# Reordering the opening of a four-layer graph kernel: VectorE's work, one low half moved between engines, and two chunks multiplied in plain fp32

### What is the reference?

```python
Xw = X @ Wv + bv                       # only its products with aw are used
sj = Xw @ aw[:d, 0];  si = Xw @ aw[d:, 0]
e = leaky_relu(sj[:, None, :] + si[:, :, None] + ab[0], 0.2)
alpha = A * exp(e)
transition = alpha / (sum(alpha, -1) + 1e-12)
H = 0
for k in range(3):                     # hop 0, hop 1, hop 2
    H = H + Xk @ Wk[k] + bk[k]
    Xk = transition @ Xk
x = layernorm(x + relu(H))             # x: (128, 64, 512) fp32, Wk: (3, 512, 512)
```

### What does the change do?

Hop 0's chunks 0 and 1 are multiplied for pairs 0 and 1 as plain fp32 matmuls of the loaded data, without waiting for the halves; the broadcast of the edge vectors comes after the first of them (chunk 0, pair 0). The halves of these chunks are still made, for the later pairs. The low half of hop 1's chunk 3 moves from GpSimd to VectorE, behind the first three edge weights. The three-row sum of the hop biases moves to the front of VectorE's work, and its load to ScalarE's queue. The edge product comes ahead of hop 0's last low half. The third transposed input, and what SP issues behind it, waits for the edge constant's matmul.

```diff
-        lows_dve = [(HOP0, c) for c in range(C)] + [(HOP2, c) for c in range(C)]
+        lows_dve = [(HOP0, c) for c in range(C)] + [(HOP1, C - 1)] + [(HOP2, c) for c in range(C)]
@@ sync
-            sp.dma_start(hop_row[:], bk0.rearrange("(o k) n -> o k n", o=1)).then_inc(s["hop_row_loaded"], 16)
             load_chunk(HOP1, C - 1)
             load(HOP2)
             load_chunk(EDGE, C - 1)
+            sp.wait_ge(s["rows_mm"], 3)
             load_xT(2)
@@ gpsimd
-            for c in range(C):
+            for c in range(C - 1):
                 low_chunk(HOP1, c)
@@ tensor
-                for c in range(C):
+                for c in range(HALF):
+                    for p in range(2):
+                        pe.wait_ge(s_xT_loaded[p], 16)
+                        wait_raw(pe, HOP0, c)
+                        mm(hop0_ps[p], xT_raw[:, p, c], raw[matrices[HOP0][1]][:, c, :], start=c == 0, stop=False)
+                        if c == p == 0:
+                            broadcast_edge_vectors()
+                for c in range(HALF, C):
                     wait_split(pe, HOP0, c)
                     for p in range(2):
-                        if p == 1 and c == 0:
-                            pe.wait_ge(s["x0T_lead"], 2)
-                        elif c == p:
-                            wait_x0T(p)
+                        wait_x0T(p)
                         rows_chunk(hop0_ps[p], p, w_hop0, c, stop=False)
...
-            broadcast_edge_vectors()
             first_hop0()
@@ scalar
+            act.dma_start(hop_row[:], bk0.rearrange("(o k) n -> o k n", o=1)).then_inc(s["hop_row_loaded"], 16)
             x0T_high(0)
             high_chunk(HOP0, 0)
-            high(feat(1, H)[:, 0:1], xT_raw[:, 1, 0:1], s_xT_loaded[1], 16, s["x0T_lead"])
-            high(feat(1, H)[:, 1:], xT_raw[:, 1, 1:], s_xT_loaded[1], 16, s["x0T_hi"])
+            x0T_high(1)
@@ vector
-            low(feat(1, L)[:, 0:1], xT_raw[:, 1, 0:1], feat(1, H)[:, 0:1], s["x0T_lead"], 1, s["x0T_lead"])
-            low(feat(1, L)[:, 1:], xT_raw[:, 1, 1:], feat(1, H)[:, 1:], s["x0T_hi"], 2, s["x0T_lo"])
-            for c in range(1, C):
+            dve.wait_ge(s["hop_row_loaded"], 16)
+            link(ve.tensor_tensor(hop_row[:, 0, :], hop_row[:, 0, :], hop_row[:, 1, :], ALU.add))
+            ve.tensor_tensor(hop_row[:, 0, :], hop_row[:, 0, :], hop_row[:, 2, :], ALU.add).then_inc(s["hop_row_sum"], 1)
+            x0T_low(1)
+            for c in range(1, C - 1):
                 low_chunk(HOP0, c)
             dve.wait_ge(s["rows_loaded"], 16 * 4)
             ve.tensor_tensor_reduce(out=edge_products[:], ...).then_inc(s["edge_sums"], 1)
+            low_chunk(HOP0, C - 1)
             dve.wait_ge(s["rows_mm"], 2)
             for c in range(C - 1):
                 edge_weight(c)
+            low_chunk(HOP1, C - 1)
             split_edge_weights(slice(0, C - 1))
-            dve.wait_ge(s["hop_row_loaded"], 16)
-            link(ve.tensor_tensor(hop_row[:, 0, :], hop_row[:, 0, :], hop_row[:, 1, :], ALU.add))
-            ve.tensor_tensor(hop_row[:, 0, :], hop_row[:, 0, :], hop_row[:, 2, :], ALU.add).then_inc(s["hop_row_sum"], 1)
             for c in range(C):
                 low_chunk(HOP2, c)
             edge_weight(C - 1)
```

More of the change, by code:

```diff
@@ L194, in build @@
             tables pool_const w_hi w_lo_dve w_lo_pool dve_setup ones_ready edge_weights
-            first_row_ready hop_row_sum edge_sums x0T_lead hop_row_loaded hop_bias_loaded rows_mm const_out
+            first_row_ready hop_row_sum edge_sums hop_row_loaded hop_bias_loaded rows_mm const_out
             set_mm set_hi set_out row_weights qk3_hi qk3_lo key_bias
```

### Where does the old version spend its time?

One profiled execution on the slowest core, in us unless ns is written; L12 is line 12 of the kernel. 1 busy time (PEld: TensorE's weight loads), 2 busy tenths in 40 slices (PEclk: granted clock), 3 DMA queues, 4 the chain that ended last, 5 costly groups with the idle time before them and its releaser, 6 DMA issues.

```text
span 295.5 us, 4752 instructions; the slowest of 8 cores (294.7 to 295.5 us)
## 1 busy us (share of the span) xinstructions
PE 286.6 (97%) x1680; PEld 252.2 (85%) x1680; DVE 194.1 (66%) x555; ACT 133.8 (45%) x288; POOL 83.8 (28%) x92
## 2 busy tenths in 40 slices
PE   8999999999999999999999999999999999999991
PEld 6778888888888888888888888898989898999990
DVE  4796777768677654765761343774658687787764
ACT  4451413333324636544432247456354635366573
POOL 3330021022121349844820037440104040311102
PEclk9999999999999999999999999999999999999998
DMA  6999998500400500514531000000000000000122
GB/s 169 323 329 149 217 231 172 158 3 22 121 0 2 122 22 1 143 42 102 143 97 47 0 0 2 0 2 1 0 2 1 2 0 2 0 2 37 71 74 107
DMA packets 14222, 21.57 MB, mean 73 GB/s; under 512 B 3428, under 2 KB 4212, under 8 KB 14198
## 3 DMA queue, kind: packets, MB, share of 16 engines
q1 hardware_dynamic: 14052, 21.16, 27.2%
q10 hardware_dynamic: 146, 0.10, 0.1%
HBM read 18.90 MB, written 2.10 MB: 71 GB/s over the span
## 4 chain that ended last, share of the span: by engine, by line
PE 89%; DVE 6%; DMA 2%; issue 1%; ACT 1%; SPq 1%
PE bank L454 57%; PE bank L681 8%; PE bank L580 7%; PE bank L469 6%; PE bank L656 4%; PE bank L448 2%; PE bank L703 2%; DMA raw<-in_L_gnn_Wk_dram 2%; DVE rw_row L1263 1%; DVE w_hop_edge_gcn L1122 1%; PE bank L545 1%; DVE w_hop_edge_gcn L1267 0%; DVE xs L1415 0%; PE bank L749 0%; PE bank L754 0%
## 5 line engine op out<-in xcount | busy, mean ns | idle before, releaser
L454 PE MATMUL bank<-w_hop_q_v_qk,featT 128*128 128x320 f32 (+1 forms) x288 | 57.8, 345 | 0.0
L454 PE MATMUL bank<-w_hop_edge_gcn,featT 128*128 128x256 f32 (+2 forms) x288 | 49.3, 323 | 0.5 <-DVE nodes L1122 0.4
L454 PEld LDWEIGHTS bank<-w_hop_q_v_qk,featT 128*128 128x128 f32 x288 | 45.4, 188 | 3.8
L454 PE MATMUL bank<-w_gcn_v,featT 128*128 128x512 f32 x192 | 47.4, 396 | 0.0
L454 PEld LDWEIGHTS bank<-w_hop_edge_gcn,featT 128*128 128x128 f32 x288 | 41.8, 190 | 5.5 <-issue 1.6
L402 POOL TENSOR_TENSOR cols<-cols 128x1 f32<-128x1 f32 x32 | 18.0, 565 | 95.2 <-DVE cols L1142 89.2
L454 PEld LDWEIGHTS bank<-w_gcn_v,featT 128*128 128x128 f32 x192 | 35.1, 188 | 6.8
L1122 DVE TENSOR_TENSOR featT<-bank,featT 128x512 fp32r<-128x512 f32 x32 | 22.0, 688 | 28.7 <-ACT featT L843 28.5
L843 ACT ACTIVATE nodes<-bank 128x512 fp32r<-128x512 f32 (+1 forms) x25 | 14.5, 579 | 44.6 <-DVE cols L1172 17.0
L860 ACT ACTIVATE xs<-xs,cols 128x512 f32<-128x512 f32 (+1 forms) x32 | 25.2, 801 | 19.7 <-DVE cols L1147 19.6
L394 POOL TENSOR_TENSOR w_hop_q_v_qk<-raw,w_hop_q_v_qk 128x512 fp32r<-128x512 f32 x12 | 15.7, 1325 | 36.3 <-ACT w_hop_q_v_qk L843 36.3
(11 more groups left out here) (138 smaller groups left out, 433.4 us busy)
## 6 DMA issues: line engine op xcount, KB each, us to landing
raw<-in_L_gnn_Wk_dram SPq DMA_DIRECT2D x12, 256.0 KB, 6.7
raw<-in_L_gnn_W_dram SPq DMA_DIRECT2D x12, 256.0 KB, 5.7
xT_raw<-in_xT_dram SPq DMA_DIRECT2D x8, 256.0 KB, 8.2
xs<-in_x_dram SPq DMA_DIRECT2D x8, 256.0 KB, 9.0
out_dram<-xs SPq DMA_DIRECT2D x7, 256.0 KB, 2.1
raw<-in_L_gnn_Wv_dram SPq DMA_DIRECT2D x4, 256.0 KB, 6.9
raw<-in_L_gnn_Wq_w_dram SPq DMA_DIRECT2D x4, 256.0 KB, 4.3
raw<-in_L_gnn_Wk_w_dram SPq DMA_DIRECT2D x4, 256.0 KB, 3.9
```

The lines of the kernel that those rows point to most:

```text
L454: last = mm(dst, featT[:, f % IN_FLIGHT, a, c, :], w[:, b, c, cols], start=c == 0 and i == 0, stop=stop and c == C - 1 and i == 2)
```

### What were the times without the change?

| | us |
|---|---|
| median of 3 runs (lowest, highest) | 298.06 (297.81, 316.47) |
| the profiled execution's own time | 297.26 |
| its span, slowest core (all cores 294.7 to 295.5) | 295.5 |
| PE busy / DVE busy / ACT busy / POOL busy | 286.6 / 194.1 / 133.8 / 83.8 |
| PE's idle time in the first 40 us that ends on another engine | 1.1 (L603), 0.6 (ACT w_hop_k), 0.4 (DVE nodes) |
| a plain fp32 128x512 matmul late in the kernel (L647, two records) | 1.0 |
| third transposed input: issue begins, ScalarE takes it up | 11.97, 20.27 |
| transposed inputs in the first 30 us: median from issue to landing | 8.3 |
| hop_row: issue begins | 8.12 |

### Faster or slower?

Run time stayed within half a per cent, down by 0.38%.

The changed kernel took 297.08 us (median of 16 executions, 296.27 to 317.15). Executions that ran some 6% or more longer, with one or both dies at a lower granted clock wherever it is on record, are left out of every ratio and mean here: three of these 16, and seven of the 16 of the kernel before beside them, whose median over all is 299.55. Over the rest the ratio to the kernel before is 0.9962, 95% interval 0.9946 to 0.9977. On 298.06 that is 1.1 us less, within 0.7 to 1.6. The first set of runs behind the experiments holds 29 more executions of the kernel before, with a mean of 297.76; the changed kernel's 13 have a mean of 297.00. By those the gain is 0.8 us.

What follows compares the result with a forecast made beforehand. The start of pair 1's hop 2, set by VectorE in the opening, was taken to bound the kernel. VectorE's low halves about 1.5 us sooner and TensorE at hop 2 near 20.2 give pair 1 1.0 us: 297.0 us, range 295.7 to 298.5.

Steps and rivals of the forecast that it cites:

- The prediction's frame: From 24.56 us on TensorE is hardly ever idle, so the end moves with the start of pair 1's hop-2 product.
- TensorE's time to hop 2: Opening, hop 0 on TensorE: six plain and twelve split matmuls end at 14.1 to 14.7 us, hop 2 starts near 20.2.
- the gain of the slowest core: Whole kernel: pair 1's start 1.0 us sooner was carried over to the kernel's time, expected at 297.0 us.
- VectorE gains 1.1 from the cast, 1.35 from the bias row, loses 0.7 by the low half, net about 1.5 us: VectorE before hop 2: its four low halves start about 1.5 us sooner, near 17.7, and end ahead of TensorE's need.
- Hop 2 for pair 0 then runs unhindered for 3.3 us, to 23.5, and pair 1 follows: TensorE in hop 2: pair 0 runs from 20.2 to 23.5 us without waits, and pair 1 starts 1.0 us sooner.
- The third transposed input, issued 3 us later, arrives too late: Load issued near 15.8 instead of 11.97 lands at 24.1, TensorE starts at 25.8, kernel takes 299.3 us; chance one in six.

### Why was the prediction right or wrong?

The main cause of the measured outcome is where VectorE sums the three rows of hop biases. Before, these two additions of 0.67 and 0.68 us stood between the split of the edge weights and hop 2's low halves, in the stretch in which TensorE is paced by VectorE; now they stand near 6 us, where VectorE was idle. Moved alone in the kernel before (with their load on ScalarE's queue), they took 0.91 us off the mean span of the cores (295.34 to 294.43); put back alone in the changed kernel, they gave back 0.93 of the change's 1.05 us.

The prediction's frame held: the end of the kernel moves by what moves the start of pair 1's hop 2. From there to the end every core took 270.7 to 271.3 us, before and after, and that start came 0.96 us earlier on average (24.20 to 23.24), where 1.0 was forecast. The total was forecast at 1.1 us less (298.06 to 297.0) and measured at 0.8 to 1.1. That the two agree is partly luck: two steps failed, TensorE's time to hop 2 and the gain of the slowest core, and their errors have opposite signs. Point by point:

- *VectorE gains 1.1 from the cast, 1.35 from the bias row, loses 0.7 by the low half, net about 1.5 us.* Right where the load of the first chunk was in time: the low halves of hop 2 started at 17.3 to 17.6 us on six cores, from 18.6 to 19.3 on all before. The cast lasted 1.1 to 1.3 us before on three cores only. On the five others GpSimd's 1.3 to 1.8 us fell on one of the bias additions, which took 1.67 to 1.80 us instead of 0.67; the loss was about the same, 1.0 to 1.1 us, but the row on which it shows was not. The low half's move is worth little after its own price: with it alone put back on GpSimd the mean span was 0.17 us longer, at the edge of the scatter.
- *The plain fp32 chunks hardly change TensorE's share; hop 0 ends at 14.1 to 14.7 us and hop 2 starts near 20.2.* This step failed: the term was mis-sized. Hop 0 ended at 13.2 to 13.8 us and hop 2 started at 19.3 to 19.7. The forecast priced the first two plain matmuls at 1.7 us each, from the pair of broadcasts that took 3.41 on the profiled core. On core 4 of the same execution that pair took 1.95, and with the change it took 1.88 on core 2. In the slow pair the weight loads of the four records start 0.85 us apart, in the fast one 0.43: half the rate. Yet the granted clock reads 1.00, 2.4 GHz, in all these stretches. The slow price belongs to TensorE's first work (up to 10.3 us in these traces) on some cores of some executions, not to the operation. It can still be met: with single parts of the change undone, one core of eight in each of two executions and two cores in a third ran most or all records of the pair slow, and hop 0 then ended at 15.1 to 15.9 us on them. The latest of these, with the granted clock at 1.00 here too:

```profile
6.92 3.62 PE L478 MATMUL bank<-edge_rows,first_row 128*128 128x512 f32 x4
10.34 2.79 PE L497 MATMUL bank<-raw,xT_raw 128*128 128x512 f32 x6
```

The Trainium skill, "TensorE: Matmul & The Clock Gate", Part 1, has matmuls at 1.2 GHz at first and at 2.4 GHz once TensorE has been busy, and says that the number of slow ones varies from run to run. The spacings of 0.85 and 0.43 us for the same records agree with its two levels, though the granted clock of these stretches doesn't show the lower one.

- *Hop 2 for pair 0 then runs unhindered for 3.3 us, to 23.5, and pair 1 follows.* On the five cores without load waits pair 1's hop 2 started at 22.7 to 23.1, as TensorE came earlier; the 24 products took 3.05 us on core 2, and the wait of 0.4 us for VectorE's low half, which the forecast dropped, stayed. TensorE's earlier arrival brings nothing by itself: with the plain chunks alone the mean span was 295.33 us against 295.31. Without them the reordering gave 294.53, with them 294.26. So once VectorE is 1.4 us earlier, TensorE's arrival is a second limit; its 0.27 us are only just outside the scatter.
- *The gain counts in full on the core that sets the time.* The forecast carried the gain of one core over to the kernel without a reason, and put waits for hop 2's matrix at nothing. This step failed. The slowest core's span fell by 0.72 us (295.92 to 295.20), the mean by 1.05: the kernel had 0.6 us between its mean and its slowest core, and has 0.9. On core 0 of the profiled execution the first chunk of the matrix was taken up at 18.17 us, ScalarE waited 2.12 us for it, and this core ended at 295.6 where five ended at 294.0 or less. With VectorE ready 1.4 us sooner, the low halves can meet a matrix that has not landed. That isn't the whole of the gap, though. With only the additions put back, VectorE was as late as before and the gap was still 0.95 us; there the slowest core of the profiled execution, 296.6 us, had both a late load and slow first matmuls. It was this loss and the too high price of TensorE's work that offset each other in the total.
- *The third transposed input, issued 3 us later, arrives too late: one chance in six.* It did not. It was issued at 15.12 us on the slowest core, ScalarE took it up at 21.51 there and at 19.9 to 20.8 on the others, ahead of hop 2's first results. The median time to landing of the transposed inputs over the kernel fell from 8.2 to 6.5 us, on the slowest core of each. With the queue released sooner the mean span was 0.20 us longer and the slowest core's 0.14, at the edge of the scatter; whether the hold helps is open, and so is what delays hop 2's load on one core or another.

### What carries over to other kernels?

Where TensorE is paced by another engine in one stretch, look for small work of that engine which nobody needs yet: two additions on a single partition, 1.35 us together, made nearly the whole gain here, while a rewrite of twelve matmuls as four brought nothing alone and about 0.3 us on top. On many cores, read the stretch on each of them before pricing it: the core of the page may run its first matmuls at another rate, and the gain that counts is that of the slowest core, which can be another one after the change (here the one whose load came last).

### What did the runs show of the hardware?

In the opening of the kernel before, each VectorE instruction with two SBUF inputs that started while GpSimd ran a `tensor_tensor` of 128x512 (five bias additions, one edge product), and each small cast from SBUF to SBUF (three), ended only after GpSimd's had ended. Core 1:

```profile
16.39 0.67 DVE L1287 TENSOR_TENSOR hop_row<-hop_row 1x512 f32<-1x512 f32 x1
16.43 1.79 POOL L394 TENSOR_TENSOR w_hop_q_v_qk<-raw,w_hop_q_v_qk 128x512 fp32r<-128x512 f32 x1 [0.73 <-ACT w_hop_q_v_qk L843]
17.09 1.67 DVE L1288 TENSOR_TENSOR hop_row<-hop_row 1x512 f32<-1x512 f32 x1
18.70 2.48 DVE L1122 TENSOR_TENSOR w_hop_edge_gcn<-raw,w_hop_edge_gcn 128x512 fp32r<-128x512 f32 x4
```

The addition that starts at 17.09 takes 1.67 us instead of 0.68, and GpSimd's instruction beside the first addition 1.79 instead of 1.3: each engine can hold up the other. In the same kernels the edge weights' reductions, with one input in SBUF and one in PSUM, kept their 0.69 us while GpSimd worked, and later in the kernel VectorE's `tensor_tensor` of 128x1 kept its 0.16 us or so beside GpSimd's instructions of 128x1. The Trainium skill, "GPSIMD Engine Reference", 1. Specifications, says that the SBUF interfaces are shared with VectorE, with contention for its instructions in a 2-port mode or with two SBUF inputs; the rows of the additions and of the reductions agree. The cast has one input; in which mode it ran no run here shows.

A plain fp32 matmul of 128x512 took 0.94 us in the pair of broadcasts on core 2 after (1.88 for two) and 1.7 on core 2 before, with a granted clock of 1.00 in both stretches.
